# A graph layer with its prologue reordered and its gathers written out straight from the index array

## The diff under test

- The order in SyncE's queue: the padding rows first, then all seven steps of the table, then what the list rows give. The place of the list arrays in the ring changes.
- VectorE's passes for the list rows, all but `least`, come behind the last step's addition to `a`.
- bt2 was added to all of `x_all` by GpSimd in seven steps; now GpSimd does so for seven blocks in two pieces, and VectorE adds it to each pair in the tail, one step more there.
- VectorE's zeroing of the ring's last slots becomes a multiplication by zero on ScalarE.
- The gathers are written out, 1236 of them, with no loop; the indices are read from `src_idx` itself. The staging copies into `idx_stage` go.
- Four groups may be gathered at first, and two more when `b_table`, the table and the local rows are stored; before it was six at once, after the list's stores.

```diff
@@ -130,14 +128,14 @@
 
         region = sb("region", [P, SLOTS * TILES * 2 * D])
         src_rows = region[0:ROWS, 0:RW].bitcast(i32)
-        dst_rows = region[0:ROWS, RW:2 * RW].bitcast(i32)
-        local_rows = region[0:ROWS, 0:RW // 2].bitcast(bf16)
+        dst_rows = region[0:ROWS, 3 * RW:4 * RW].bitcast(i32)
+        local_rows = region[0:ROWS, 2 * RW:2 * RW + RW // 2].bitcast(bf16)
         src_rows_f = region[0:ROWS, 2 * RW:3 * RW]
-        dst_rows_f = region[0:ROWS, 3 * RW:4 * RW]
+        dst_rows_f = region[0:ROWS, RW:2 * RW]
         ring = region[:, :].rearrange("p (t f) -> p t f", f=2 * D)
         gates = region[:, 0:BLOCKS * P]
 
-        idx_stage = sb("idx_stage", [P, 2, STAGED], i32)
+        idx_stage = sb("idx_stage", [P, TILES], i32)
         b_window = sb("b_window", [P, WINDOWS, 3, D], bf16)
         node_bc = sb("node_bc", [P, WINDOWS, GE], bf16)
...
@@ -683,40 +680,35 @@
                 sp.dma_start(dst_bc[:, :], v.rearrange("(o f) -> o f", o=1).to_broadcast([P, n])).then_inc(late_params_in, 16)
             sp.dma_start(wg_sb[:, :, :], Wg.rearrange("(c k) f -> k c f", c=2)).then_inc(late_params_in, 16)
 
-            tab = table[0:BLOCKS * P, :].rearrange("(b p) f -> p b f", p=P)
-
-            def store_table(i):
-                sp.wait_ge(h_set, i + 1)
-                sp.dma_start(steps(tab, i)[:, :, D:2 * D], steps(h_all, i)).then_inc(table_stored, 16)
-                sp.wait_ge(a_set, i + 1)
-                sp.dma_start(steps(tab, i)[:, :, 0:D], steps(a_all, i)).then_inc(table_stored, 16)
-
-            with sp.Fori(0, STEPS - 1) as i:
-                store_table(i)
-
-            sp.wait_ge(cols_out, 4)
-            for half in range(2):
-                c = CHUNK_TILES + half * STAGED
-                sp.dma_start(idx_stage[:, half, :], src_idx[:, c:c + STAGED]).then_inc(idx_staged[half], 16)
-            sp.sem_inc(slots_free, AHEAD)
-
-            sp.wait_ge(first_set, 2)
-            sp.dma_start(first_row[0:1, LAG:LAG + GROUPS], first_int[0:ROWS, :]).then_inc(rows_in, 16)
-            sp.dma_start(first_dram[0:1, :].rearrange("o (p g) -> (o p) g", g=RG), least[0:ROWS, :]).then_inc(bc_moved, 16)
-            sp.wait_ge(span_set, 1)
-            sp.dma_start(more_row[0:1, :], span_int[0:ROWS, :]).then_inc(rows_in, 16)
-            sp.wait_ge(extremes_set, 2)
-            sp.dma_start(node_rows[0:ROWS, :], local_rows).then_inc(local_rows_stored, 16)
-            store_table(STEPS - 1)
-            sp.wait_ge(bc_moved, 16)
-            sp.dma_start(first_bc[:, :], first_dram[0:1, :].to_broadcast([P, GROUPS])).then_inc(bc_in, 16)
-
             sp.wait_ge(spread_zeroed, 1)
             for i in range(2):
                 sp.dma_start(b_table[(BLOCKS + i) * P:(BLOCKS + i + 1) * P, :].rearrange("p (k f) -> p k f", k=3), onehot[:, 0:3, :]).then_inc(b_padded, 16)
             sp.dma_start(node_rows[ROWS:ROWS + 1, 0:B_AHEAD * GE].rearrange("o (a n) -> (o a) n", n=P), onehot[0:B_AHEAD * TILES, 0, :]).then_inc(b_padded, 16)
             sp.dma_start(table[BLOCKS * P:(UNITS + 1) * P, :].rearrange("(b p) f -> p b f", p=P),
                          weighted[:, 0, :, :].rearrange("p (b t) n -> p b (t n)", b=2)).then_inc(b_padded, 16)
+            tab = table[0:BLOCKS * P, :].rearrange("(b p) f -> p b f", p=P)
+
+            def store_table(i):
+                sp.wait_ge(h_set, i + 1)
+                sp.dma_start(steps(tab, i)[:, :, D:2 * D], steps(h_all, i)).then_inc(table_stored, 16)
+                sp.wait_ge(a_set, i + 1)
+                sp.dma_start(steps(tab, i)[:, :, 0:D], steps(a_all, i)).then_inc(table_stored, 16)
+
+            with sp.Fori(0, STEPS) as i:
+                store_table(i)
+
+            sp.sem_inc(slots_free, SLOTS // 2)
+
+            sp.wait_ge(extremes_set, 1)
+            sp.dma_start(node_rows[0:ROWS, :], local_rows).then_inc(local_rows_stored, 16)
+            sp.wait_ge(first_set, 2)
+            sp.dma_start(first_dram[0:1, :].rearrange("o (p g) -> (o p) g", g=RG), least[0:ROWS, :]).then_inc(bc_moved, 16)
+            sp.dma_start(first_row[0:1, LAG:LAG + GROUPS], first_int[0:ROWS, :]).then_inc(rows_in, 16)
+            sp.wait_ge(span_set, 1)
+            sp.dma_start(more_row[0:1, :], span_int[0:ROWS, :]).then_inc(rows_in, 16)
+            sp.wait_ge(bc_moved, 16)
+            sp.dma_start(first_bc[:, :], first_dram[0:1, :].to_broadcast([P, GROUPS])).then_inc(bc_in, 16)
+
             b_tab = b_table[0:BLOCKS * P, :].rearrange("(b p) (k f) -> p b k f", p=P, k=3)
             for i in range(STEPS):
...
@@ -737,6 +729,7 @@
                 sp.wait_ge(b_stored[i], 16 * len(range(i, STEPS, B_STEPS)))
             sp.wait_ge(table_stored, 32 * STEPS)
             sp.wait_ge(local_rows_stored, 16)
+            sp.sem_inc(slots_free, AHEAD - SLOTS // 2)
             sp.sem_inc(groups_ready, LEAD - 1)
             for g in range(B_AHEAD):
                 load_window(CHUNK_GROUPS + g, g)
@@ -754,12 +747,6 @@
 
                 sp.wait_ge(gathered[k], (r + (base + 1)) * (16 * TILES))
                 sp.sem_inc(groups_ready, 1)
-                if k % HALF == HALF - 1:
-
-                    half = k // HALF
-                    sp.dma_start(idx_stage[:, half, :],
-                                 src_idx[:, ds((r + 1) * (SLOTS * TILES) + (base * SLOTS * TILES + CHUNK_TILES + half * STAGED), STAGED)]).then_inc(idx_staged[half], 16)
-
                 sp.wait_ge(sum_psum, at(k + AHEAD - SLOTS))
                 sp.sem_inc(slots_free, 1)
...
@@ -888,33 +873,27 @@
 
 
             pool.wait_ge(late_params_in, 16 * LATE_PARAMS)
-            with pool.Fori(0, STEPS) as i:
-                pool.wait_ge(xT_psum, i + 1)
-                pool.tensor_tensor(steps(x_all, i), steps(x_all, i), step_bc(bt2_bc), ALU.add).then_inc(xb_set, 1)
-
+            for i, last_step in ((0, 1), (1, STEPS)):
+                pool.wait_ge(xT_psum, last_step)
+                of = rest_blocks(x_all, i)
+                pool.tensor_tensor(of, of, bt2_bc[:, :].unsqueeze(1).to_broadcast([P, REST_BLOCKS[i][1], D]), ALU.add).then_inc(xb_set, 1)
 
             pool.wait_ge(table_stored, 32 * STEPS)
             pool.wait_ge(cols_T, 8)
-            pool.wait_ge(local_rows_stored, 16)
-
-            def gather_group(r, k):
-                half, c = k // HALF, (k % HALF) * TILES
-                if k % HALF == 0:
-                    pool.wait_ge(idx_staged[half], (r + 1) * 16)
-
-                pool.wait_ge(slots_free, r * SLOTS + (k + 1))
-                pool.sem_inc(pool_turn, 1)
+
+            def gather_group(g):
+                pool.wait_ge(slots_free, g + 1)
+                pool.sem_inc(turn_begun, 1)
                 for t in range(TILES):
+                    c = CHUNK_TILES + g * TILES + t
                     pool.indirect_dma_start(
-                        out=ring[:, k * TILES + t, :], out_offset=None, in_=table[:, :],
-                        in_offset=bass.IndirectOffsetOnAxis(ap=idx_stage[:, half, c + t:c + t + 1].bitcast(u32), axis=0),
-                    ).then_inc(gathered[k], 16)
-
-            with pool.Fori(0, EDGE_GROUPS // SLOTS) as r:
-                for k in range(SLOTS):
-                    gather_group(r, k)
-            for k in range(EDGE_GROUPS % SLOTS):
-                gather_group(EDGE_GROUPS // SLOTS, k)
+                        out=ring[:, g % SLOTS * TILES + t, :], out_offset=None, in_=table[:, :],
+                        in_offset=bass.IndirectOffsetOnAxis(ap=src_idx[:, c:c + 1].bitcast(u32), axis=0),
+                    ).then_inc(gathered[g % SLOTS], 16)
+
+            pool.wait_ge(cols_out, 4)
+            for g in range(EDGE_GROUPS):
+                gather_group(g)
 
 
...
@@ -1002,6 +981,9 @@
             with act.Fori(0, STEPS) as i:
                 act.activation(aggrT[:, ds(i * W, W)], hT_all[:, ds(i * W, W)], ACT.Copy, scale=-1.0).then_inc(aggr_begun, 1)
 
+
+            act.wait_ge(span_set, 1)
+            act.activation(region[:, 3 * RW:4 * RW], hT_all[:, 0:RW], ACT.Copy, scale=0.0).then_inc(ring_zeroed, 1)
 
             act.wait_ge(late_params_in, 16 * LATE_PARAMS)
             act.preload_act_table(ACT.Sigmoid)
@@ -1259,6 +1241,7 @@
             pe.sem_inc(sum_psum, LEAD - 3)
             pe.wait_ge(ident_bf_set, 1)
             pe.wait_ge(edge_ready, 1)
+            pe.wait_ge(ring_zeroed, 1)
 
             def sum_group(at, k):
...
@@ -1487,19 +1470,21 @@
                     dve.wait_ge(dst_loaded, 16 * LIST_DMAS)
                     by_group = dst_rows.rearrange("p (g e) -> p g e", e=GE)
                     dve.tensor_reduce(least[0:ROWS, :], by_group, AX, ALU.min).then_inc(first_set, 1)
-                    dve.tensor_reduce(greatest[0:ROWS, :], by_group, AX, ALU.max).then_inc(extremes_set, 1)
-                    dve.wait_ge(extremes_set, 1)
-                    dve.tensor_copy(first_int[0:ROWS, :], least[0:ROWS, :]).then_inc(first_set, 1)
-                    dve.wait_ge(src_cast, 1)
```

(42 more changed lines are left out.)

## The program it belongs to

```python
h = relu(_ln(x @ W1 + b1, g1, bt1))
h_src = h[row]
ef = concatenate([h_src, h[col]], axis=1)
edge_weights = sigmoid(relu(ef @ We1 + be1) @ We2 + be2)[:, 0]
aggr = segment_sum(edge_weights[:, None] * h_src, col, num_segments=n)
gate = sigmoid(concatenate([h, aggr], axis=-1) @ Wg + bg)
h_new = gate * aggr + (1.0 - gate) * h
x = _layernorm(x + _ln(h_new, g2, bt2), axis=-1)
```

## The kernel as it stood

| what | value |
|---|---|
| median of 3 runs | 1676.5 us (1675.06 to 1679.21) |
| the profiled execution | 1673.16 us, span 1671.2 us |
| busy share | TensorE matmul 76%, VectorE 78%, ScalarE 47%, GpSimd 72% |
| chain that ended last | GpSimd 46%, issue 20%, VectorE 11%, DMA 10%, TensorE 8% |
| GpSimd's gathers, first and last start | 73.5 us and 1632.7 us |

### Its profile

The page is one execution under the profiler, slowest core; times in us unless marked ns, Lnnn a source line. Parts: engine busy times, 40 slices in busy tenths (PEclk is TensorE's granted clock), DMA queues, the critical chain, the costliest instruction groups (busy, mean ns, idle before and its releaser), DMA issues.

```text
span 1671.2 us, 45769 instructions
## 1 busy us (share of the span) xinstructions
PE 1266.1 (76%) x12304; PEld 1095.7 (66%) x12305; DVE 1296.6 (78%) x6314; ACT 791.3 (47%) x2648; POOL 1201.6 (72%) x1260
## 2 busy tenths in 40 slices
PE   7747888766777666665789788788888788788884
PEld 6635555544455555555688787787778787787783
DVE  7889998888888887876567777687777677777776
ACT  5633233322223232223466666566666556566663
POOL 4277777777777777777777777777777777777770
PEclk9979889899888888887899999999999989899996
DMA  7675555555555555555666666676666666667662
GB/s 187 205 209 154 153 153 156 152 149 149 151 150 151 151 150 151 151 150 152 186 206 202 184 196 197 182 205 191 186 204 190 201 183 196 194 187 204 184 201 51
DMA packets 218610, 290.63 MB, mean 174 GB/s; under 512 B 45658, under 2 KB 165806, under 8 KB 218258
## 3 DMA queue, kind: packets, MB, share of 16 engines
q0 software_dynamic: 59328, 162.08, 34.2%
q1 hardware_dynamic: 158132, 126.30, 26.8%
q10 hardware_dynamic: 992, 0.33, 0.1%
HBM read 272.29 MB, written 15.64 MB: 172 GB/s over the span
## 4 chain that ended last, share of the span: by engine, by line
POOL 46%; issue 20%; DVE 11%; DMA 10%; PE 8%; SPq 1%; ACT 1%; DVEq 1%; POOLq 1%; ACTq 0%
POOL region L908 46%; DMA parts<-slot_rows 5%; DMA region<-node_table,idx_stage 3%; PE psum L568 3%; PE psum L543 2%; DMA idx_stage<-src_idx 1%; DVE relu_dot L553 1%; DVE psum L548 1%; DVE onehotT L527 1%; DVE parts L585 1%; PE psum L598 0%; SPq L731 0%; DVEq L1587 0%; DVE parts L584 0%; PE psum L630 0%
## 5 line engine op out<-in xcount | busy, mean ns | idle before, releaser
L908 POOL DMA_INDIRECT region<-node_table,idx_stage x1236 | 1182.2, 956 | 408.9 <-issue 401.2
L568 PE MATMUL psum<-weighted,region 128*128 128x128 f32 x2488 | 387.7, 305 | 0.6 <-DVE aggrT L572 0.6
L543 PE MATMUL psum<-b_window,onehotT 128*128 128x128 bf16 x3708 | 288.6, 234 | 114.7 <-DVE onehotT L527 114.3
L558 ACT ACTIVATE weight<-score,be_bc 128x4 f32<-128x4 f32 x310 | 92.0, 297 | 579.7 <-DVE relu_dot L553 578.9
L562 ACT ACTIVATE weighted<-psum,weight 128x128 f32<-128x128 bf16 x1240 | 353.5, 368 | 16.2 <-PE psum L531 3.6
L568 PEld LDWEIGHTS psum<-weighted,region 128*128 128x128 f32 x2488 | 343.1, 214 | 0.7 <-ACT weighted L562 0.7
L543 PEld LDWEIGHTS psum<-b_window,onehotT 128*128 128x128 bf16 x3708 | 243.1, 105 | 131.6 <-issue 107.8
L553 DVE SCALAR_TENSOR_TENSOR relu_dot<-psum,we_bc 128x128 bf16<-128x128 f32 x1240 | 286.4, 287 | 12.4 <-DVE psum L548 1.3
L548 DVE TENSOR_TENSOR psum<-psum,region 128x512 f32<-128x512 f32 x310 | 213.6, 689 | 73.4 <-SPq L756 73.0
L590 PE MATMUL psum<-parts 128*128 128x500 bf16 (+2 forms) x340 | 111.3, 388 | 122.7 <-DVE parts L585 112.2
L598 PE MATMUL psum<-parts 128*128 128x256 bf16 x1176 | 199.7, 280 | 1.9 <-ACT weighted L562 1.8
(11 more groups left out here) (193 smaller groups left out, 1637.9 us busy)
## 6 DMA issues: line engine op xcount, KB each, us to landing
node_bc<-node_rows SPq DMA_DIRECT2D x312, 128.0 KB
b_window<-b_table SPq DMA_DIRECT2D x312, 96.0 KB
parts<-slot_rows SPq DMA_DIRECT2D x50, 512.0 KB
region<-node_table,idx_stage POOLq DMA_INDIRECT x1236
parts<-node_table SPq DMA_DIRECT2D x50, 128.0 KB
b_table<-parts SPq DMA_DIRECT2D x7, 672.0 KB, 5.8
node_table<-h_all SPq DMA_DIRECT2D x7, 448.0 KB, 3.2
node_table<-aggrT SPq DMA_DIRECT2D x7, 448.0 KB, 3.8
```

The costliest lines, as they stand in the source:

```text
L543: last = eng.matmul(ps_z[i][:, t, :], onehotT[:, i, t, :], b_window[:, window, k, :], start=(k == 0), stop=(k == 2))
L568: last = eng.matmul(ps_sum, ring[:, slot * TILES + t, D:2 * D], weighted[:, i, t, :], start=(t == 0), stop=(t == TILES - 1))
L908: pool.indirect_dma_start(out=ring[:, k * TILES + t, :], out_offset=None, in_=table[:, :], in_offset=bass.IndirectOffsetOnAxis(ap=idx_stag ...
```

## A guess before measuring

The prediction took GpSimd's run of 1236 gathers to bound the kernel; 4.9 us from an earlier start plus 1.7 us of staging waits, about 6.5 us less, gave 1670.0 us, range 1662 to 1680.

## Timing with the edit

About level: a run takes 0.36% less time than it did.

| kernel | median (lowest to highest) | runs | ratio to before, 95% interval |
|---|---|---|---|
| before | 1675.31 us (1674.06 to 1679.21) | 5 | 1 |
| changed | 1669.31 us (1666.23 to 1671.68) | 5 | 0.9964 [0.9947, 0.9981] |

6.0 us less. The two profiled executions stand closer: 1671.39 us here, span 1669.6 us, against 1673.16 and 1671.2 us. This one is among the slower of its kernel, that one was faster than any of the five timed runs before. A pair of traces is therefore read for places, not for the sum.

What follows compares the result with a forecast made beforehand.

Steps and rivals of the forecast that it cites:

- an earlier start: Start of the gathers: of 8 us gained there, only about 4.9 us survive the wait for the `b_table` stores.
- The end follows the train of gathers: Whole kernel: the end moves only with the start of GpSimd's 1236 gathers, stalls inside them, or the tail behind.
- No faster gather in straight code, and no stalls for fetching it: Gathers: spacing unchanged, 0.956 us plus 0.30 us of issue each; fetch stalls only in the slower case.
- The slower kernel that the prediction feared: Gathers: fetch stalls of 0.3 us per eight groups (12 us), or as long a fifth-group wait; about 1688 us, slower 0.13.
- The straight form saves 1.7 us of staging waits: Gathers: staging waits of 4.1 us over eight gathers, 0.30 of each usual issue, so about 1.7 us saved.
- The bt2 move returns 3.2 us of the start: Prologue: a VectorE normalisation overlapped by GpSimd's additions took 4.2 us against 0.6; most returns, say 3.2 us.
- The new order brings the gathers to 65 us: Prologue: last addition to `a` and its table store no longer wait behind list work; gathers begin near 65, not 73.5.
- The limit of four groups eats the early start: Early gathers: four groups last about 20 us; the fifth waits for `b_table` stores ending near 90, so 4.9 us survive.
- The tail's extra step has slack: Tail: the added bt2 step has slack; no time was added for it in the sum.

## Looking back

### Why the time was as predicted, and which steps were not

The main cause of the 6.0 us is the move of the bt2 additions out of GpSimd's prologue. With this part alone the old kernel took 1671.72 us against 1677.83 (0.9961 [0.9948, 0.9975]); with everything else of the change and the additions put back it took 1674.87 us against 1675.74 (0.9991 [0.9978, 1.0003]). Beside the additions VectorE is held up: two blocks normalised took 4.2 us instead of 0.6, and in two of the four traces with these additions a small operation later took 1.86 and 1.87 us instead of 0.17. All that follows, the tables and the gathers' steady run, comes later. GpSimd's own time is not what counts: in the first trace before, its additions ended at 42.6 us, and it then stood idle for 31 us before its first gather.

The prediction's sum, about 6.5 us, was near the 6.0 measured, and the time, 1670.0 us, near 1669.31. That the number came so near is in part luck. The sum was 4.9 us for an earlier start plus 1.7 us for the straight gathers; the second was not seen, and the first was made up of the wrong parts:

- *The end follows the train of gathers.* Broadly right. Letting one group fewer go at first delayed the seventh group by 3.3 us and added 2.2 us to the time (0.9974 [0.9963, 0.9985] of before). It is the steady run that counts, by the ninth group or so, not the first gather.
- *No faster gather in straight code, and no stalls for fetching it.* Right: 956 ns on average in both kernels, and in the changed kernel 1209 gaps put down to issue with none above 0.3 us. The slower kernel that the prediction feared did not come about: its stalls of 12 us are not there; its wait at the fifth group is, 6.4 us.
- *The straight form saves 1.7 us of staging waits.* Not seen. Alone it gave 0.9996 [0.9986, 1.0005], 0.7 us; with the staged, looped gathers put back into the changed kernel the ratio was 0.9962 [0.9949, 0.9975], no worse than the changed kernel's 0.9964. The intervals still leave room for 1.7 us. The long wait of 2.0 us stood in the first trace before and, as 2.2 us, in the one with bt2 moved alone; in the second trace before, and with the staged gathers put back into the changed kernel, no such wait was over 0.3 us. It is not a fixed cost that can be added up, and the old kernel with bt2 moved had the whole gain with such a wait in its trace.
- *The bt2 move returns 3.2 us of the start.* The right mechanism, priced too low: the move alone is worth about 6 us (1677.83 less 1671.72). One trace was taken as typical; a second of the same kernel showed a second step held up, first gathers at 75.4 instead of 73.5, and the fifth group at 97.7 instead of 94.9.
- *The new order brings the gathers to 65 us, of which the stores of `b_table`, ending near 90, let 4.9 us survive.* The start was right, 65.45. The rest failed: the stores were done at about 93.2, and the fifth group was 1.7 us earlier than in the first trace before (4.5 us earlier than in the second). With the old order and bt2 moved, gathers began at 69.7 but the fifth group at 91.2, 2.0 us before the changed kernel. The new order puts two list passes of 2.28 us each between the last addition to `a` and the first difference for `b_table`, which starts at 66.06 us; it stood at 65.76 in the kernel before and at 62.05 with bt2 moved alone. The first store of `b_table` is issued at 69.28 with the new order and at 68.28 without it. The new order gives back what it won; by the ninth group, 113.3 against 113.2, the two are level, although the kernel with the old order had lost 2.2 us to a staging wait just there.
- *The limit of four groups eats the early start.* Failed as a cause. Releasing the fifth and sixth group early moved the 6.4 us wait to the seventh, 5.0 us there, since SyncE's queue hands slots back only behind the same stores and the first windows; the time was 1669.09 us, 0.9961 of before, as the changed kernel.
- *The tail's extra step has slack.* Not separated, but no cost shows: the kernel with bt2 moved alone has that step and the whole gain. From the start of the last group of gathers to the end, the five traces with the step take 39.9 to 44.6 us and the four without it 39.7 to 42.6, too wide a scatter to price it.

What stays open is how one trace's train maps on one median: the kernel with three groups at first has its ninth group at 116.6 and a ratio of 0.9974, the one with straight gathers alone has 116.1 and 0.9996. Part of this may be that a trace is one execution: that of the straight gathers took 1669.55 us, the fastest of twelve with a median of 1674.77.

### What to carry to other kernels

Bulk elementwise work on GpSimd is not free merely because GpSimd is idle: look in the timeline for VectorE operations that take several times their usual length while it runs, and move it to a place where neither engine is on the path. When several parts are changed at once, a sum that comes out right doesn't show that its terms are right; take one part out of the change, and make that part alone. Before a stall of a few us in the prologue is priced from one trace, take a second trace of the same kernel.

### What the runs showed of the hardware

**VectorE beside GpSimd's additions.** Each of two normalising instructions took about as long as one whole addition (2.08 us) instead of 0.30: 4.21 or 4.22 us for the pair, in all four traces of kernels that have the seven long additions. In the first trace before the two start at 34.26 and 36.36 us, the additions beside them at 34.27 and 36.32. Beside a shorter addition the loss is shorter: in the changed kernel the small operation that computes the shift takes 1.01 us beside an addition of 1.00 us. The statistics (1.45 us for seven) and the additions from PSUM (1.06 to 1.09 us) kept their time in the same stretch. The Trainium skill, page "SBUF — State Buffer", section "Who interferes with whom", states that VectorE and GpSimd share one pair of SBUF ports as an exclusive lock, held for a whole instruction; it counts among the VectorE operations that want it `tensor_scalar` in a two-port mode, and any with two SBUF inputs while GpSimd reads SBUF. The traces agree on both, the `tensor_scalar` pair at 4.22 us and the two-input shift, only 7 elements wide, at 1.87 us; that the pair ran in a two-port mode no trace shows.

**TensorE's clock near the end** differs from one execution to the next. In the changed kernel's trace the granted clock was 0.50 (1.2 GHz) from 1650 to 1655 us, and four gate products that start at 1648.93 took 3.35 us; in the first trace before it was 0.79, part of the stretch at 2.4 GHz, and the four, from 1651.67, took 2.20. TensorE had waited 2.4 us just ahead of them in both. The change is not the reason: over the nine traces the four take 2.13 to 3.36 us, and the longest is that of the old kernel with straight gathers alone. The stretch's line (bounds and length, TensorE busy, granted clock, DMA share, GB/s), the changed kernel first, then the kernel before:

```profile
1650.00:1655.00 5.00, 4.23 (x11) 0.50 0.00 0
```

```profile
1650.00:1655.00 5.00, 2.90 (x8) 0.79 0.00 2
```
